# Where the expert weights are cast from f32 to bf16, and in what order the tiles run, in an eight-core mixture-of-experts layer

## The diff under test

The copies in DRAM are gone. GpSimd's queue loads the f32 weights of the first shared pair and of the static units into SBUF with a cast, straight into the buffers that TensorE reads. SyncE writes back what is used again: all of the shared expert, and the first 9 of 11 gate and up blocks of each routed expert. The gathered units take these 9 blocks from the bf16 copy; the other 2 blocks and all 4 down blocks they gather from the f32 inputs with a cast. A buffer that is written back is free only when the write-back has landed. Shared pairs and static units alternate. The norm stage works in other buffers, so that weights of the first pair are loaded during it, and ScalarE's dt work runs three tiles later.

```diff
+NBF = 9
-FIRST = [(0, 1), (2, 3), (4, 5)]
-FINAL = [(6,), (7,)]
+ORDER_OF_UNITS = [("S", (0, 1)), ("R", 0), ("R", 1), ("S", (2, 3)), ("R", 2), ("R", 3), ("S", (4, 5)), ("R", 4),
+                  ("R", 5), ("R", 6)] + [("D", t) for t in range(NDYN)] + [("S", (6,)), ("S", (7,))]
...
-    rgu_bf = internal("rgu_bf", [ER * NPAIR * 128, 4096], BF16)
-    rwd_bf = internal("rwd_bf", [ER * NWDB * 128, WDC], BF16)
+    rgu_bf = internal("rgu_bf", [ER * NBF * 128, 4096], BF16)
...
-    wdtT = hidA[:].rearrange("p k t -> p (k t)")[:, 0:G * H].rearrange("p (k h) -> p k h", k=G)
-    xt = [reg[:, 1024 * i:1024 * (i + 1)] for i in range(3)]
-    dto = reg[:, 3072:5120].bitcast(BF16).rearrange("p (g t) -> p g t", g=G)
+    wdtT = scn[:, 0:4096].bitcast(BF16).rearrange("p (k h) -> p k h", k=G)
+    xt = [scn[:, 4096 + 1024 * i:5120 + 1024 * i] for i in range(3)]
+    dto = scn[:, 7168:9216].bitcast(BF16).rearrange("p (g t) -> p g t", g=G)
...
-            if i >= 4:
-                dt_pair(i // 4 - 1, i % 4)
+            if i >= 7:
+                dt_pair((i - 3) // 4 - 1, (i - 3) % 4)
...
-        def convert(q):
-            e, b = q // NCONV, q % NCONV
-            if q >= 8:
-                p.wait_ge(conv[q % 8], 16 * (q // 8))
...
-            p.dma_start(out=dst, in_=src).then_inc(conv[q % 8], 16)
...
+        def dyn_rows(t, b):
+            return idxW[:, t, b:b + 1] if b < NBF else idxF[:, t, b - NBF:b - NBF + 1]
+
+        def load_gu(n, b):
+            blk, u = n * NPAIR + b, UNITS[n]
+            if blk < NGU:
+                p.wait_ge(v_norm, 10 + 4 * b)
+            else:
+                p.wait_ge(pe_up, gu_free(blk))
+                if written(blk - NGU):
+                    p.wait_ge(wb_gu[blk % NGU], wb_count(blk - NGU))
+            if u["kind"] == "D":
+                p.indirect_dma_start(out=gu[blk % NGU][:], out_offset=None, in_=rgu_bf if b < NBF else rgu_hbm,
+                                     in_offset=bass.IndirectOffsetOnAxis(ap=dyn_rows(u["which"], b), axis=0)
+                                     ).then_inc(gt_gu[blk % NGU], 16)
+            else:
+                r0 = 128 * b
+                if u["kind"] == "R":
+                    r0 += 128 * NPAIR * u["which"]
+                p.dma_start(out=gu[blk % NGU][:], in_=(sgu_hbm if n == 0 else rgu_hbm)[r0:r0 + 128, :]
+                            ).then_inc(gt_gu[blk % NGU], 16)
+
+        def load_wd(n, k):
+            u = UNITS[n]
+            if n:
+                p.wait_ge(pe_down, u["db"] - 1 + k // 2)
+                p.wait_ge(wb_wd[k], 16)
+            elif k < 3:
+                p.wait_ge(v_norm, 25 + 3 * k)
+            else:
+                p.wait_ge(v_r, R_ALL[0])
+            if u["kind"] == "D":
+                p.indirect_dma_start(out=wd[k][:], out_offset=None, in_=rwd_hbm,
...
+                p.dma_start(out=wd[k][:], in_=(swd_hbm if n == 0 else rwd_hbm)[r0:r0 + 128, :]).then_inc(gt_wd[k], 16)
...
+    def written(blk):
+
+        u, b = UNITS[blk // NPAIR], blk % NPAIR
+        return blk < NPAIR or u["kind"] == "R" and b < NBF
...
+        def write_back(n, what, b):
+            if what == "wb_gu":
+                blk = n * NPAIR + b
+                to, r0 = (sgu_bf, 128 * b) if n == 0 else (rgu_bf, 128 * (NBF * UNITS[n]["which"] + b))
+                s_.wait_ge(gt_gu[blk % NGU], gu_count(blk, True))
+                s_.dma_start(out=to[r0:r0 + 128, :], in_=gu[blk % NGU][:]).then_inc(wb_gu[blk % NGU], 16)
+            else:
+                s_.wait_ge(gt_wd[b], wd_count(0, True))
+                s_.dma_start(out=swd_bf[128 * b:128 * (b + 1), :], in_=wd[b][:]).then_inc(wb_wd[b], 16)
```

More of the change, by code:

```diff
@@ L30 @@
 WDC = 11 * 512
-NCONV = NPAIR + NWDB
+NBF = 9
 NSLAB = 2 * G * BPC
 NSET = 3
-FIRST = [(0, 1), (2, 3), (4, 5)]
-FINAL = [(6,), (7,)]
+ORDER_OF_UNITS = [("S", (0, 1)), ("R", 0), ("R", 1), ("S", (2, 3)), ("R", 2), ("R", 3), ("S", (4, 5)), ("R", 4),
+                  ("R", 5), ("R", 6)] + [("D", t) for t in range(NDYN)] + [("S", (6,)), ("S", (7,))]
+NFINAL = 2
 def make_units():
     units, gates, downs, chunks, routed = [], 0, 0, 0, 0
-    todo = [("S", c, None) for c in FIRST] + [("R", (None,), e) for e in range(ER)]
-    todo += [("D", (None,), t) for t in range(NDYN)] + [("S", c, None) for c in FINAL]
     slot = 0
-    for kind, ck, which in todo:
+    for kind, which in ORDER_OF_UNITS:
+        ck = which if kind == "S" else (None,)
         nc_ = len(ck)
@@ L58 @@
 NU = len(UNITS)
-NU1 = NU - len(FINAL)
+NU1 = NU - NFINAL
+NEARLY = NCK - NFINAL
+PAST2 = 1 + max(n for n, u in enumerate(UNITS) if u["nc"] == 2)
+FIRST_D = min(n for n, u in enumerate(UNITS) if u["kind"] == "D")
 OWNER = [n for n, u in enumerate(UNITS) for _ in range(u["nc"])]
@@ L108 @@
         for _j in range(4):
-            XT_AT[_p["sg"] + KI * _p["nc"] - 18 + 4 * _j] = (4 * _u["ri"] + _j, _n + 1)
+            XT_AT[_p["sd"] + (-18 if _p["nc"] == 1 else -2) + 4 * _j] = (4 * _u["ri"] + _j, _n + 1)
 def combine_plan():
-    early = list(range(4 * (NCK - len(FINAL))))
+    early = list(range(4 * (NEARLY)))
     order, where = [], {}
@@ L163, in build_nc @@
     rb_hbm = ext("rb", [ER])
-    wgu_hbm = [ext(f"wgu{e}", [NPAIR * 128 * 2, 2048]) for e in range(ER + 1)]
-    wd_hbm = [ext(f"wd{e}", [NWDB * 352, 2048]) for e in range(ER + 1)]
+    sgu_hbm = ext("sgu", [NPAIR * 128, 4096])
+    swd_hbm = ext("swd", [NWDB * 128, WDC])
+    rgu_hbm = ext("rgu", [ER * NPAIR * 128, 4096])
+    rwd_hbm = ext("rwd", [ER * NWDB * 128, WDC])
     sgu_bf = internal("sgu_bf", [NPAIR * 128, 4096], BF16)
     swd_bf = internal("swd_bf", [NWDB * 128, WDC], BF16)
-    rgu_bf = internal("rgu_bf", [ER * NPAIR * 128, 4096], BF16)
-    rwd_bf = internal("rwd_bf", [ER * NWDB * 128, WDC], BF16)
+    rgu_bf = internal("rgu_bf", [ER * NBF * 128, 4096], BF16)
     xn_d = internal("xn_d", [TOK, H], BF16)
@@ L205, in build_nc @@
     hid = [hidA[:], reg[:].bitcast(BF16).rearrange("p (k t) -> p k t", k=KI)]
-    wdtT = hidA[:].rearrange("p k t -> p (k t)")[:, 0:G * H].rearrange("p (k h) -> p k h", k=G)
-    xt = [reg[:, 1024 * i:1024 * (i + 1)] for i in range(3)]
-    dto = reg[:, 3072:5120].bitcast(BF16).rearrange("p (g t) -> p g t", g=G)
+    wdtT = scn[:, 0:4096].bitcast(BF16).rearrange("p (k h) -> p k h", k=G)
+    xt = [scn[:, 4096 + 1024 * i:5120 + 1024 * i] for i in range(3)]
+    dto = scn[:, 7168:9216].bitcast(BF16).rearrange("p (g t) -> p g t", g=G)
     NE = NLN * ER
-    rtmp = [reg[:, NE * i:NE * (i + 1)] for i in range(12)]
+    rtmp = [wd[3][:, 2 * NE * i:2 * NE * (i + 1)].bitcast(F32) for i in range(12)]
     dts = [scn[:, 512 * i:512 * (i + 1)].bitcast(BF16) for i in range(2)]
@@ L262, in build_nc @@
     ext_s = sb("ext_s", [128, NDYN], F32)
-    idxW = sb("idxW", [128, NDYN, NPAIR], I32)
+    idxW = sb("idxW", [128, NDYN, NBF], I32)
+    idxF = sb("idxF", [128, NDYN, NPAIR - NBF], I32)
     idxD = sb("idxD", [128, NDYN, NWDB], I32)
@@ L279, in build_nc @@
         sem("ld_const"), sem("ld_wdt"), sem("zeroed"), sem("scattered"), sem("ld_idx"))
-    conv = sems("conv", 8)
+    wb_gu, wb_wd = sems("wb_gu", NGU), sems("wb_wd", NWDB)
     ld_slab = sems("ld_slab", 2)
@@ L449, in vector_engine @@
         chain(v.tensor_scalar(out=ext_f[:], in0=ext_f[:], scalar1=float(ER - 1), scalar2=None, op0=ALU.min))
-        for rows, blocks, to in ((NPAIR * 128, NPAIR, idxW), (NWDB * 128, NWDB, idxD)):
+        for rows, b0, b1, to in ((NBF * 128, 0, NBF, idxW), (NPAIR * 128, NBF, NPAIR, idxF),
+                                 (NWDB * 128, 0, NWDB, idxD)):
             chain(v.tensor_scalar(out=ext_s[:], in0=ext_f[:], scalar1=float(rows), scalar2=None, op0=ALU.mult))
-            chain(v.tensor_tensor(out=to[:], in0=ext_s[:].unsqueeze(2).to_broadcast([128, NDYN, blocks]),
-                                  in1=cw[:, 0:blocks].unsqueeze(1).to_broadcast([128, NDYN, blocks]), op=ALU.add))
+            chain(v.tensor_tensor(out=to[:], in0=ext_s[:].unsqueeze(2).to_broadcast([128, NDYN, b1 - b0]),
+                                  in1=cw[:, b0:b1].unsqueeze(1).to_broadcast([128, NDYN, b1 - b0]), op=ALU.add))
         R_DYN[0] = done[0]
@@ L500, in combine_a @@
             v.wait_ge(ld_yg[m % NSET], 32 * (m // NSET + 1))
-            v.wait_ge(ld_c[m % NSET], 16 * sum(3 if o < 4 * (NCK - len(FINAL)) else 2
+            v.wait_ge(ld_c[m % NSET], 16 * sum(3 if o < 4 * (NEARLY) else 2
                                                for o in ORDER[m % NSET:m + 1:NSET]))
-            if t < 4 * (NCK - len(FINAL)):
+            if t < 4 * (NEARLY):
                 v.scalar_tensor_tensor(out=sh, in0=ya, scalar=w1[:, t:t + 1], in1=sh, op0=ALU.mult,
@@ L512, in early_upto @@
         def early_upto(m):
-            return sum(o < 4 * (NCK - len(FINAL)) for o in ORDER[:m + 1])
+            return sum(o < 4 * (NEARLY) for o in ORDER[:m + 1])
         def final_upto(m):
@@ L655, in tensor_engine @@
                 w0 = it % 2 * 2048
-                if u["kind"] == "D":
+                if by_pool(n):
```

(126 more changed lines are left out.)

## The program it belongs to

```python
xn = layernorm(x)                                   # x: [16, 2048, 1024] f32
dt = softplus(xn @ W_dt.T + b_dt)
# scan over time, 16 states per channel
state = exp(dt * A) * state + dt * B * xn
s = (state * C).sum(n) + D * xn

def expert(h, g, u, d): return (silu(h @ g.T) * (h @ u.T)) @ d.T
w = top2_normalized(softmax(xn @ wr.T + rb))        # 7 routed experts
y = expert(xn, sg, su, sd) + sum(w[..., e] * expert(xn, rg[e], ru[e], rd[e]) for e in range(7))
out = x + s * silu(y)
```

## Where the time went without the edit

| what | value |
|---|---|
| time, median of 3 | 5172.62 us (5170.01 to 5592.26) |
| the profiled execution, its own time | 5169.95 us |
| its span, slowest core (core 6) | 5168.4 us |
| spans of the 8 cores | 5108.9 to 5168.4 us |
| busy: TensorE, VectorE, ScalarE, GpSimd | 73%, 58%, 26%, 13% |
| granted TensorE clock, mean of core 6 | 0.893 |
| moved by DMA on this core | 857.01 MB |

### One profiled run, no edit

The page is one execution under the profiler, slowest core; times in us unless marked ns, Lnnn a source line. Parts: engine busy times, 40 slices in busy tenths (PEclk is TensorE's granted clock), DMA queues, the critical chain, the costliest instruction groups (busy, mean ns, idle before and its releaser), DMA issues.

```text
span 5168.4 us, 55825 instructions; the slowest of 8 cores (5108.9 to 5168.4 us)
## 1 busy us (share of the span) xinstructions
PE 3755.4 (73%) x17892; PEld 1724.3 (33%) x17892; DVE 2974.5 (58%) x2988; ACT 1356.8 (26%) x1777; POOL 679.2 (13%) x584
## 2 busy tenths in 40 slices
PE   0001553570999647364999999999999999999655
PEld 0000221230444223122444444444444444444222
DVE  0000221460888536253888887888888887883455
ACT  0000221120333212121333333333333333331111
POOL 1000005000000101010000112212222212220121
PEclk9985776785999878687999999999999999999877
DMA  9999333999323769999555545565555555555877
GB/s 123 118 119 128 122 114 88 132 171 127 112 102 120 119 99 195 145 173 181 184 188 179 178 171 173 177 208 202 176 188 181 185 175 173 186 192 206 290 281 251
DMA packets 201341, 857.01 MB, mean 166 GB/s; under 512 B 55266, under 2 KB 72034, under 8 KB 142178
## 3 DMA queue, kind: packets, MB, share of 16 engines
q0 software_dynamic: 57776, 456.74, 41.8%
q1 hardware_dynamic: 73138, 321.19, 18.9%
q10 hardware_dynamic: 70144, 75.52, 4.2%
HBM read 884.75 MB, written 247.54 MB: 219 GB/s over the span
## 4 chain that ended last, share of the span: by engine, by line
PE 64%; another core or an unknown queue 18%; DMA 8%; issue 5%; DVE 2%; ACT 1%; ACTq 1%; POOL 0%; DVEq 0%; SPq 0%; POOLq 0%
PE ps_g L666 21%; PE ps_u L672 21%; PE ps_d L695 19%; DMA y_d<-ysb 3%; DMA scanreg<-y_d,yslot 2%; DMA out<-scanreg 2%; PE ps_u L592 1%; PE ps_g L592 1%; DMA ysh_d<-ysb 1%; PE ps_x L630 1%; DMA out<-region 1%; ACTq L815 1%; DMA region<-y_d,yslot 1%; PE ps_x L602 0%
## 5 line engine op out<-in xcount | busy, mean ns | idle before, releaser
L666 PE MATMUL ps_g<-xT,gub 128*128 128x512 bf16 x5280 | 1276.3, 385 | 269.8 <-DVE tsb L534 121.2
L695 PE MATMUL ps_d<-wdb,hidA 128*128 128x512 bf16 x4752 | 1064.0, 386 | 466.7 <-ACT ysb L809 417.7
L672 PE MATMUL ps_u<-xT,gub 128*128 128x512 bf16 x5280 | 1258.2, 381 | 30.9 <-DVE region L544 23.2
L695 PEld LDWEIGHTS ps_d<-wdb,hidA 128*128 128x128 bf16 x4752 | 470.2, 99 | 1053.0 <-issue 515.5
L666 PEld LDWEIGHTS ps_g<-xT,gub 128*128 128x128 bf16 x5280 | 516.3, 99 | 888.8 <-issue 309.4
L795 ACT ACTIVATE tsb<-ps_g 128x512 f32<-128x512 f32 x660 | 391.7, 596 | 1511.1 <-PE ps_g L666 1411.2
L534 DVE SCALAR_TENSOR_TENSOR tsb<-tsb,ps_g 128x512 f32<-128x512 f32 x660 | 446.7, 677 | 559.8 <-ACT tsb L795 510.1
L672 PEld LDWEIGHTS ps_u<-xT,gub 128*128 128x128 bf16 x5280 | 520.1, 99 | 667.0 <-issue 54.0
L476 DVE TENSOR_TENSOR_SCAN scanreg<-scanreg,carry 128x1024 f32<-128x1024 f32 x256 | 601.2, 2349 | 245.4 <-ACT scanreg L757 243.7
L476 DVE TENSOR_TENSOR_SCAN scanreg<-scanreg 128x1024 f32<-128x1024 f32 x256 | 584.7, 2284 | 219.4 <-ACT scanreg L757 217.8
L486 DVE SCALAR_TENSOR_TENSOR scanreg<-scanreg,cb 128x1024 f32<-128x1024 f32 (+1 forms) x512 | 656.4, 1282 | 83.7 <-DVE scanreg L476 53.9
(11 more groups left out here) (130 smaller groups left out, 1311.4 us busy)
## 6 DMA issues: line engine op xcount, KB each, us to landing
rgu_bf<-wgu POOLq DMA_DIRECT2D x77, 1024.0 KB, 80.3
gub<-rgu_bf SPq DMA_DIRECT2D x77, 1024.0 KB
gub<-sgu_bf SPq DMA_DIRECT2D x55, 1024.0 KB
y_d<-ysb ACTq DMA_DIRECT2D x176, 256.0 KB, 2.0
rwd_bf<-wd POOLq DMA_DIRECT2D x28, 1408.0 KB, 91.7
wdb<-rwd_bf SPq DMA_DIRECT2D x28, 1408.0 KB, 11.9
wdb<-swd_bf SPq DMA_DIRECT2D x20, 1408.0 KB, 13.6
region<-x SPq DMA_DIRECT2D x42, 512.0 KB, 4.9
```

The source lines that it names most:

```text
L666: mm = pe.matmul(ps_g[k % 2][:], gu[blk % NGU][:, w0 + 256 * kk:w0 + 256 * kk + 128], x_[:, kk, :], start=(kk == 0), stop=(kk == G - 1))
L672: mm = pe.matmul(ps_u[k % 2][:], gu[blk % NGU][:, w0 + 256 * kk + 128:w0 + 256 * kk + 256], x_[:, kk, :], start=(kk == 0), stop=(kk == G - 1))
L695: mm = pe.matmul(ps_d[f % 2][:], hid[c][:, kt, 128 * (j % 4):128 * (j % 4 + 1)], wd[2 * hh + kt // 11][:, TS * (kt % 11):TS * (kt % 11 + 1 ...
```

## A guess before measuring

Up to about 2,430 us cast copies, not arithmetic, were taken to bound the kernel. Start 515, shared pairs 700, static units 1,160, gathered units 1,770 and end 478 summed to 4,623 us; predicted 4,640, range 4,390 to 4,930.

## On the chip

New time over old: 0.8446, so faster.

| | before | after |
|---|---|---|
| runs without a disturbance | 5170.01, 5172.62 us | 4375.09, 4360.55 us |
| median of the first four executions, disturbed ones included | 5382.44 us | 4697.33 us |
| ratio of the undisturbed runs | | 0.8446, 95% interval 0.8385 to 0.8507 |
| span of the core shown below | 5168.4 us (core 6) | 4359.1 us (core 5) |

The account below looks back on a forecast made before the run.

Parts of the forecast that it names:

- The jam goes: Down projections: they wait 437 us for stores stuck behind the casts; the change takes out the DRAM-to-DRAM pass.
- The norm stage should then need about 360 us plus some 130 us of routing: Start of the kernel: norm tiles at 11.1 us each once left alone, routing as before, steady units from 515 us.
- Shared pairs, 700 us: Three shared pairs: 226 us each, 700 us in all with the first one's casts.
- Static units, 165 us each: Seven static units: TensorE waits for DMA; 124 us casts at 140 GB/s, 27 write-back, 15 other; 1,160 us.
- Gathered units, 118 us each: Fifteen gathered units: 92 us of DMA under TensorE's 113, but in bursts; 118 us with a few stalls, 1,770 us.
- The end, 478 us: End stage after the routed units: keeps its 478 us.
- The way to lose: Every unit: casts stay at 111 GB/s, stores jam; static units 215 us, gathered 140, pairs 260; about 5,380 us.
- the forecast's upper bound for a cast: Static units' casts into SBUF: at most 175 GB/s, half the gathers' 350, since f32 reads double.

## Review

### Why the prediction was right on the direction and too small on the size

The prediction was 4,640 us, 532 less than before. The changed kernel took about 4,367, 805 less, just under the low end of the range, 4,390. The main cause was forecast and is shown: the pass that copied all weights in DRAM cost the old kernel 1,004 us, because without any cast it took 4,166 us. The change pays about 285 us of that back in the static units, where the casts now lie (1,099.7 us against 814.9 without a cast), 45 us elsewhere, and wins another 136 us at the start by ScalarE's new order. That closes the account: 4,165 + 285 + 45 - 136 = 4,359.

- *The jam goes.* Right. The 437 us that down steps waited for stores became 20. Stores issued into a burst of the old casts took 57 to 67 us to land, and one 133; now a store takes some 2 us, and 17.5 at the most where casts run beside it. The packets show why. From 1,130 to 1,270 us of the old kernel the queues of GpSimd, SyncE and ScalarE passed 721, 723 and 689 packets, almost one for one, though 14.51, 1.86 and 0.18 MB. So each packet of a store costs the time of a cast's packet: 2.97 us on the mean for the old casts (1,295 packets that filled 96.2% of 16 engines for 250 us), 0.87 us for the casts into SBUF (1,348 in 86.2% of 85 us). A store has about 9 packets on each engine (4,608 packets of ScalarE's queue for the 32 dt stores of the same size in the first 300 us of the new kernel, 144 each over 16 engines). Two stores in flight then need 53 us beside the old casts and 16 beside the new ones, an estimate beside the measured 57 to 67 and 17.5; the 133 us were behind a store of the scan that was cut into packets of 256 bytes. The Trainium skill, page "DMA: Bandwidth & Descriptors", section "SWDGE vs HWDGE vs iDMA", says that each DMA engine goes round its queues in turn; the trace agrees, by the equal numbers of packets.
- *"The norm stage should then need about 360 us plus some 130 us of routing": the step that failed, in both terms.* 11.1 us a tile was read from a stretch without casts and taken for the stage's own pace. It was a ring of waits between ScalarE, TensorE and VectorE, and the change's last edit, dt work three tiles later, opens it. The diff showed it and the sum gave it no price. With the old order put back into the changed kernel the stage took 10.2 us a tile, the first unit started at 386 us and the kernel took 4,477 to 4,484; with the new order, 6.0 us, 252 us and about 4,367. The first unit was forecast in steady flow from 515 us, so this is 134 of the 263 us. The other 129 are mainly the routing, which the sum put ahead of the first unit: TensorE began that unit 39 us after the last tile, and 41 us in the old kernel. The routing's index DMAs (271 to 366 us) run beside the first pair and cost part of what that pair took more than forecast.
- *Shared pairs, 700 us.* They took 792: the first pair took 320 and not 248. It takes 309 to 324 us in every variant of the new kernel and 312 in the old one without casts, so leaving the casts out does not take the excess away. In the changed kernel 52 us of it is one wait for a cast that sits in GpSimd's queue behind 64 index DMAs; in the old kernel without casts TensorE lost 75 us of this pair in four other waits, 38 of them without a name in the trace. What else lies under it was not tried.
- *Static units, 165 us each.* They took 157, and TensorE waits there for casts, as forecast (207 us). The cast rate into SBUF is 156 GB/s and not the 140 assumed. The write-back is worth 16 us a unit, shown by leaving it out, and not 27. Only five of the nine blocks are written in the gate steps, where the DMA engines are full; without them these steps took 12 us less, and the down steps 4. The other four blocks go out while the unit before still runs, and why they cost so little stays open in part: the DMA engines were 0.88 to 0.95 busy in the down steps before four of the seven units.
- *Gathered units, 118 us each.* 1,769.6 / 15 = 118.0, by two errors that cancel, which is luck: an undelayed unit takes 116.2 us in either kernel and not the 113 that was read, and the stalls add 1.8 us and not 5.
- *The end, 478 us.* It took 446, against 432 before; the window that the 478 was read from began 46 us before the last gathered unit of the old kernel had ended.
- *The way to lose* needed casts into SBUF at 111 GB/s and stores jammed behind them. Neither came: 156 GB/s, and stores that land within 17.5 us.
- The order of units, which the prediction had not priced, is worth nothing measurable: with all shared pairs first the changed kernel took 4,354 to 4,357 us, and about 4,367 with the two kinds in turn.

In sum: 515 to 252 (-263), shared +92, static -60, gathered 0, end -32 turn the forecast 4,623 into 4,360.

### What to carry to other kernels

A large background copy costs by what waits for it: look at what stands behind it in the same in-order queue, and at small loads and stores whose landing gates a compute step. Count the packets of such a store, as here each paid for one packet of the copy. Before a stage's pace in a clean stretch is called its own, look for a ring of waits between engines in it, and price every edit of the diff that touches one of them. A write-back of 9.4 MB a unit cost 16 us here and not the 27 of its bytes, so split bytes by the step in which they move before adding them up.

### What the runs showed of the hardware that was not expected

The rate of a casting DMA differed with where it wrote: 111 GB/s as written for DRAM to DRAM (26.82 MB in 96.2% of 250 us), 156 into SBUF beside write-backs and 165 nearly alone (11.85 MB in 92.1% of 78 us), on a core whose plain gathers ran at 350 GB/s (70.42 MB in 44.8% of 450 us). Half the gathers' rate, 175, was the forecast's upper bound for a cast, and 165 comes near it. Counted at DRAM, where a cast reads f32 and the first kind also writes bf16, the same four figures are 334, 312, 330 and 349 GB/s, close to one another. The packets differ too (20.7 KB on the mean from DRAM to DRAM, 8.5 KB into SBUF), and what sets the rate was not tried. The DMA queues shared the engines by packets and not by bytes: 1,295 packets of GpSimd's queue and 1,295 of SyncE's from 50 to 300 us of the old kernel, 26.82 and 1.95 MB. And a stage with its DMA engines half idle (0.48) and its busiest engine, TensorE, at 58% can still run well below its pace: with ScalarE's order of work alone changed, the norm stage went from 10.2 to 6.0 us a tile, at a DMA share of 0.83.
